# Five PSUM banks for sums: two for main sums and three for second turns, in place of three and two

### What does this kernel compute?

```python
A1 = a * adj;  A1[diagonal] += 1 - a
x = layernorm(x + relu((A1 / A1.sum(1)) @ x @ W.T + b))                      # product 0
x = layernorm(x + x @ W_self + (adj @ x / max(adj.sum(1), 1)) @ W_neigh)     # product 1
u = x
for _ in range(3):                                                           # products 2 to 6
    v = mlp_uv(adj @ u)      # three layers with leaky relu, slope 0.01
    u = mlp_vu(adj @ v)      # the last one is not needed
x = layernorm(x + v)
x = layernorm(x + (adj / adj.sum(1)) @ x @ W_in + (adj.T / adj.sum(0)) @ x @ W_out)  # products 7 and 8
```

### What was edited?

`BANKS`, the number of `ps_main` banks, goes from 3 to 2, and a new constant `PARTS`, the number of `ps_part` banks, is 3 where a fixed 2 stood. The plan uses both: a main row may open when its number in the order is below the number of aggregated rows plus `BANKS`, and at most `PARTS` rows of second turns are open at a time. The rest follows from that: the bank of a row is its number modulo the count, and the waits for a free bank look as many rows back.

```diff
-BANKS = 3
+BANKS = 2
+PARTS = 3
...
         if part:
             if (q, w.row) in self.part_open:
                 return left > 1 or self.part_open[0] == (q, w.row)
-            return len(self.part_open) < (2 if left > 1 else 1)
+            return len(self.part_open) < (PARTS if left > 1 else 1)
         if left == 1 and self.ended != ORDER[q, w.row]:
             return False
         if (q, w.row) == (NPROD - 1, 0):
             return True
         return ORDER[q, w.row] < self.aggregated + BANKS
...
         ps_main = [psum(f"ps_main{i}", [P, CH]) for i in range(BANKS)]
-        ps_part = [psum(f"ps_part{i}", [P, CH]) for i in range(2)]
+        ps_part = [psum(f"ps_part{i}", [P, CH]) for i in range(PARTS)]
...
-                    nc.scalar.copy(partial[:, row % (NCH - 1), :], ps_part[j % 2][:, :]).then_inc(part_copied, 1)
+                    nc.scalar.copy(partial[:, row % (NCH - 1), :], ps_part[j % PARTS][:, :]).then_inc(part_copied, 1)
...
-                bank = ps_part[part % 2] if t.part else main_bank(t.q, t.row)
+                bank = ps_part[part % PARTS] if t.part else main_bank(t.q, t.row)
                 if half == 0:
-                    if t.first and t.part and part >= 2:
-                        pe.wait_ge(part_copied, part - 1)
+                    if t.first and t.part and part >= PARTS:
+                        pe.wait_ge(part_copied, part - PARTS + 1)
```

### What did one profiled run look like?

The page is one execution under the profiler, slowest core; times in us unless marked ns, Lnnn a source line. Parts: engine busy times, 40 slices in busy tenths (PEclk is TensorE's granted clock), DMA queues, the critical chain, the costliest instruction groups (busy, mean ns, idle before and its releaser), DMA issues.

```text
span 1769.3 us, 19425 instructions
## 1 busy us (share of the span) xinstructions
PE 1741.7 (98%) x7736; PEld 1399.1 (79%) x7736; DVE 1226.3 (69%) x1266; ACT 933.5 (53%) x1184; POOL 0.2 (0%) x4
## 2 busy tenths in 40 slices
PE   6999999999999999999999999999999999999998
PEld 2557778888888888888888888888888888888886
DVE  4999889875585545655475457554588666889986
ACT  0223445745555445654475446554565455667775
POOL 0000000000000000000000000000000000000000
PEclk9999999999999999999999999999999999999999
DMA  9756456545574546565565557364665567998994
GB/s 360 319 205 261 176 200 252 220 145 213 193 307 169 212 167 252 186 229 194 200 262 200 198 206 289 139 246 183 219 249 222 214 231 290 386 376 334 375 391 159
DMA packets 66954, 425.81 MB, mean 241 GB/s; under 512 B 7984, under 2 KB 13872, under 8 KB 15920
## 3 DMA queue, kind: packets, MB, share of 16 engines
q1 hardware_dynamic: 59616, 421.55, 62.8%
q10 hardware_dynamic: 7248, 3.02, 0.6%
HBM read 422.45 MB, written 2.10 MB: 240 GB/s over the span
## 4 chain that ended last, share of the span: by engine, by line
PE 96%; DMA 1%; ACTq 1%; DVE 0%; ACT 0%; issue 0%
PE ps_main L992 18%; PE ps_main L993 18%; PE ps_main L991 18%; PE ps_part L991 9%; PE ps_part L993 9%; PE ps_part L992 9%; PE ps_main L997 6%; PE ps_rows L1007 4%; DMA rb_b<-in_b 1%; ACTq L739 1%; PE ps_h L1001 1%; PE ps_h L1003 1%; PE ps_h L1002 1%; PE ps_h L991 0%; PE ps_h L1021 0%; PE ps_h L993 0%
## 5 line engine op out<-in xcount | busy, mean ns | idle before, releaser
L981 DVE TENSOR_TENSOR pool<-land,pool 128x2048 fp32r<-128x2048 f32 x362 | 823.0, 2287 | 316.8 <-ACT pool L667 274.5
L667 ACT CAST pool<-land 128x2048 fp32r<-128x2048 f32 x298 | 568.7, 1912 | 344.6 <-PE ps_part L993 182.9
L991 PE MATMUL ps_main<-pool,x_hi 128*128 128x512 f32 x1416 | 557.9, 394 | 0.0
L993 PE MATMUL ps_main<-pool,x_lo 128*128 128x512 f32 x1416 | 551.6, 390 | 0.0
L992 PE MATMUL ps_main<-pool,x_hi 128*128 128x512 f32 x1416 | 551.4, 389 | 0.0
L991 PEld LDWEIGHTS ps_main<-pool,x_hi 128*128 128x128 f32 x1416 | 266.0, 188 | 55.7 <-issue 1.4
L992 PEld LDWEIGHTS ps_main<-pool,x_hi 128*128 128x128 f32 x1416 | 266.0, 188 | 55.6 <-issue 1.7
L993 PEld LDWEIGHTS ps_main<-pool,x_lo 128*128 128x128 f32 x1416 | 265.8, 188 | 55.5
L991 PE MATMUL ps_part<-pool,x_hi 128*128 128x512 f32 x712 | 282.5, 397 | 0.7 <-DVE x_lo L923 0.7
L993 PE MATMUL ps_part<-pool,x_lo 128*128 128x512 f32 x712 | 277.4, 390 | 0.0
L992 PE MATMUL ps_part<-pool,x_hi 128*128 128x512 f32 x712 | 277.3, 389 | 0.0
(11 more groups left out here) (121 smaller groups left out, 869.7 us busy)
## 6 DMA issues: line engine op xcount, KB each, us to landing
land<-in_at SPq DMA_DIRECT2D x334, 1024.0 KB, 4.9
land<-in_a SPq DMA_DIRECT2D x64, 1024.0 KB, 7.1
x_res<-in_x SPq DMA_DIRECT2D x8, 256.0 KB, 13.6
out<-h ACTq DMA_DIRECT2D x8, 256.0 KB, 13.7
agg<-in_xt SPq DMA_DIRECT2D x4, 256.0 KB, 9.5
h<-in_xt SPq DMA_DIRECT2D x4, 256.0 KB, 6.9
w_uv_W<-in_uv_W ACTq DMA_DIRECT2D x3, 64.0 KB, 13.5
w_vu_W<-in_vu_W ACTq DMA_DIRECT2D x3, 64.0 KB, 16.8
```

Of the source, the lines that this page charges most:

```text
L667: nc.scalar.copy(pool[:, HI[v], :], loaded(v)).then_inc(act_groups, 1)
L981: nc.vector.tensor_tensor(pool[:, RAW[v], :], loaded(v), pool[:, HI[v], :].bitcast(F32), ALU.subtract).then_inc(lo_done, 1)
L991: nc.tensor.matmul(bank[:, :], tile(hi, jt), block_hi, start=t.first and j == 0, stop=False)
L993: return nc.tensor.matmul(bank[:, :], tile(lo, jt), block_hi, start=False, stop=t.final and j == GJ - 1)
```

### What were the times without the change?

| | |
|---|---|
| time, median of 3 runs | 1770.45 us (1769.38 to 1770.53) |
| the profiled execution: its time / its span | 1771.07 us / 1769.3 us |
| TensorE matmuls (PE) | 1741.7 us busy, 98% of the span |
| VectorE (DVE) | 1226.3 us, 69% |
| ScalarE (ACT) | 933.5 us, 53% |
| main split matmuls (L991 to L993, `ps_main`) | 3 x 1416, about 390 ns each |
| second-turn matmuls (L991 to L993, `ps_part`) | 3 x 712, about 390 ns each |
| DMA | 425.81 MB, 241 GB/s mean |

### What was expected?

The prediction took TensorE to bound the kernel, busy for 1741.7 of 1769.3 us. Four borders at 2.0 us (8 us) and two at 0 to 1 us each gave a forecast of 1778.5 us, range 1770.5 to 1789.

### What happened to the run time?

The edit cost 1.3% of the run time.

The changed kernel takes 1793.05 us (median of 4 runs, 1791.42 to 1794.38) against 1770.49 us before: 22.6 us more, a ratio of 1.013 with a 95% interval of 1.0115 to 1.0146.

The account below looks back on a forecast made before the run.

Parts of the forecast that it names:

- The gap computed for the border before product 6: Before product 6, TensorE has one main turn left, to about 1280.2 us, then stands still until x_lo at 1282.2: 2.0 us.
- the most to gain: TensorE's waits lie nearly all in the start and its work stays the same, so the change gains at most about 2 us.
- the sum over the borders: Standing time of TensorE between products: 4 x 2.0 = 8 us, plus 0 to 1 us at each of two other borders.
- the four borders between MLP products: Taken to look alike, each with TensorE standing still for 2.0 us: 4 x 2.0 = 8 us.
- the two behind normalised products: Borders before products 1 and 2: shorter chains, estimated to cost 0 to 1 us each.
- The rival in the prediction: At the borders, two second turns saved through the third bank fill each gap; time stays at 1770 us; within 0.2%: chance 0.20.

### Why was the prediction wrong?

**Main cause.** With two main banks the third row of a product can't open before its first row is aggregated. Two main turns (5.4 us of matmuls) that had covered the chain of the preceding product's last row therefore move behind it, and TensorE stands still at the six borders before products 1 to 6. With a further main bank used by those third rows alone the kernel took 1769.57 us, the time of the kernel before (1770.26 us beside it); with the third bank for second turns taken away it stayed slow at 1795.28 us, with the same waits. So the whole loss of 22.6 us comes from these two turns at each border: from the standing still itself and from the lower clock that follows it.

**The direction and the mechanism were right.** Slower was forecast, by a gap at each border where the third row's two turns are missing. The gap computed for the border before product 6, 2.0 us, measured 1.87 us there and at the two borders ahead of it. Nor was the gap won back later: the new trace ends 22.5 us behind the old one. One reading was short without bearing on the sum: the list of waits before the change has two waits of 0.7 us for a product's input, not one, and its waits outside the start come to 3.2 us, where the most to gain was put at about 2 us.

**The step that failed was the sum over the borders.** It took "the four borders between MLP products" as alike, 4 x 2.0 us, and gave 0 to 1 us each to the two behind normalised products, 8 to 10 us in all. The six borders took 23.9 us. Measured by how much later the same step stands in the new trace than in the old:

| border before product | predicted us | measured us | of which half-rate clock |
|---|---|---|---|
| 1 | 0 to 1 | 5.4 | 2.3 |
| 2 | 0 to 1 | 2.0 | none |
| 3 | 2.0 | 6.7 | 2.3 |
| 4 and 5 | 2.0 each | 2.1 each | none |
| 6, and all behind it | 2.0 | 5.6 | 1.6 |

With the 1.4 us gained at the start this is 22.5 us. The first two borders took 7.4 us together. Their split takes over the 2.0 us by which the border before product 2 held up the kernel with the further bank in products 1 and 3 alone: there the `rows` step of product 0's last row stood 0.84 us earlier than in the kernel before, and that of product 2's 1.15 us later. Of the last 5.6 us, 1.6 are clock and about 2.2 the wait with its restart; the rest, about 1.8 us, lies behind it, up to the last product (one wait of 0.98 us for `agg` at 1622.30 us is part of it), and wasn't taken apart. Where the traces with such waits kept the clock at the border before product 6, this last part was 4.0 us.

- *Before product 3* the same sum gives twice as much. The gap is the time from where the two blocked turns used to start to where the chunk is there. In the kernel before they started at 701.61 us, and `x_lo` was there at 705.21 + 0.68 = 705.9 us: 4.3 us. The wait measured 4.17 us. These lines are of the kernel before:

```profile
701.61 0.48 PE L991 MATMUL ps_main<-pool,x_hi 128*128 128x512 f32 x1
...
705.21 0.68 DVE L923 TENSOR_TENSOR x_lo<-ps_rows,x_hi 128x512 fp32r<-128x512 f32 x1
```

  The last row's chain is longer here than before product 6, the border from which the forecast was drawn. In the changed kernel TensorE turns to second turns at 688.14 us and `x_lo` is there at 711.21 + 0.68 = 711.9 us, 23.8 us later, against 20.6 us before product 6. Of the 3.2 us, 2.2 lie ahead of the `rows` step (688.14 to 706.81 us, against 1278.57 to 1294.99), where product 2's chain has one layer more on TensorE (`lin1`), and 0.9 between `rows` and `x_lo`. How much the layer alone makes was not measured. In the kernel before no wait showed here, as three main turns hid the longer chain too.

```profile
688.14 0.39 PE L992 MATMUL ps_part<-pool,x_hi 128*128 128x512 f32 x1
```

```profile
711.21 0.68 DVE L924 TENSOR_TENSOR x_lo<-ps_rows,x_hi 128x512 fp32r<-128x512 f32 x1
```

- *Before product 1* the chain is shorter, as forecast: 15.7 us in the kernel before, from 305.06 us, where TensorE is done with the row, to the end of its `x_lo` at 320.8. But TensorE has less to run meanwhile, and it is held up ahead of `x_lo`: the chain ends in a normalisation and then in transpositions on TensorE, which wait for `x_res`. In the kernel before the two blocked turns started at 315.08 us, and `x_res` was there at 316.86 + 1.12 = 318.0 us, 2.9 us later:

```profile
315.08 0.39 PE L991 MATMUL ps_main<-pool,x_hi 128*128 128x512 f32 x1
...
316.86 1.12 DVE L917 TENSOR_SCALAR x_res<-pre,moments,rstd 128x128 f32<-128x128 f32 x4
```

  In the changed kernel TensorE waited three times, 2.80 us for `x_res` first:

```profile
316.65 0.66 PE L1029 MATMUL ps_h<-ident,x_res 128*128 128x128 f32 x4 [2.80 <-DVE x_res L918]
318.07 1.08 PE L1029 MATMUL ps_h<-ident,x_res 128*128 128x128 f32 x4 [0.77 <-ACT h L677]
319.54 0.77 PE L992 MATMUL ps_main<-pool,x_hi 128*128 128x512 f32 x1 [0.39 <-DVE x_lo L924]
```

- *The clock was not in the sum at all.* At three of the gaps the granted clock fell from 2.4 to 1.2 GHz, and the matmuls behind them ran at half pace for 3.4 to 4.8 us (the clock was 0.52 of full in the stretch from 712 to 717 us, with matmuls 0.43 us apart in place of 0.23): 6.2 us were lost. With unread matmuls put into the waits the clock stayed full behind the gaps before products 3 and 6, and the kernel took 1789.04 us, though the matmuls behind each gap still had to wait for the same chunk. The Trainium skill says in "TensorE: Matmul & The Clock Gate", section "HAM oscillation — how this bites in real kernels", that a wait for data between groups of matmuls can make the next group start at the low clock; the trace agrees, with the 0.52 above.

**The rival in the prediction,** that second turns would be saved up in the third bank and fill the gaps, fell: without that bank the planned order of every engine is the same, and the kernel took 1795.28 us.

### What carries over to other kernels?

Work that hides a latency shows up as no wait at all, so the price of taking it away can't be read from the list of waits: measure at every border when the cover that goes used to start and when the awaited input is there, since one border isn't like the next (2.0 and 4.3 us here, and both could be read from the kernel before). To the standstill of TensorE add what its clock loses behind it. And before a buffer is given to one use at the cost of another, look whether the planned order changes when only the one is given: here the additional bank for second turns changed nothing.

A kernel whose order is planned ahead can also be asked itself. Stepped through for both kernels, the imagined time of `Plan` ends at 7883 units with the change and at 7777 without; with 12 units for a turn of 2.72 us, the 106 units are 24 us. The plan knows nothing of the clock and gives the borders before products 4 and 5 more than they took (3.4 us each, where 2.1 was measured), so that it comes so near to 22.6 us is in part luck. But it has the borders unlike one another: 6.3 us for the first two together, 5.4 us before product 3.

### What did the runs show of the hardware that was not expected?

A wait of 1.87 us was followed, at times, by a halving of TensorE's clock: in the three traces that have such waits (the changed kernel, the one with two and two banks, the one with the further main bank in products 1 and 3; nine waits of about 1.87 us) it fell behind three (before product 6 in one trace, before products 4 and 5 in another), and held behind six, at the same borders in the other traces among them. Each fall cost 1.6 us there, and 1.6 to 2.3 us behind the longer waits. The times scatter accordingly: the runs with the change spread over 3.0 us and those with two and two banks over 5.5 us (the shortest, 1790.47 us, at a mean granted clock of 0.994, the other three, from 1794.93 us, at 0.991), against 2.0 us for the kernel before in 13 runs and 1.7 us for the four with filled waits. During the two longest slow stretches of the changed kernel the DMA share was 0.00, so transfers didn't make them.
